# Step orders of two loop bodies given as written lists instead of computed ones

**Profiler page.** One profiled execution on the slowest core, in us unless ns is written; L12 is line 12 of the kernel. 1 busy time (PEld: TensorE's weight loads), 2 busy tenths in 40 slices (PEclk: granted clock), 3 DMA queues, 4 the chain that ended last, 5 costly groups with the idle time before them and its releaser, 6 DMA issues. The chain is left out here.

```text
span 2578.0 us, 51329 instructions
## 1 busy us (share of the span) xinstructions
PE 2069.0 (80%) x14166; PEld 1400.4 (54%) x14166; DVE 1596.0 (62%) x6106; ACT 1358.8 (53%) x2893; POOL 881.0 (34%) x953
## 2 busy tenths in 40 slices
PE   5789999999999999949999656767676676599995
PEld 3456666666666666626665444545545454366663
DVE  3477777777777777736555346565656655355552
ACT  3577888888888888715444332323223232154442
POOL 3111111111111111126777612222231313177776
PEclk8788888888888888869999867676777777699998
DMA  5100000000000000036777511101010100377774
GB/s 199 56 16 15 16 17 17 17 17 17 17 17 17 17 17 17 14 110 155 178 178 169 110 30 32 31 29 33 25 37 25 33 25 25 128 160 176 181 175 81
DMA packets 125947, 168.85 MB, mean 65 GB/s; under 512 B 17288, under 2 KB 93968, under 8 KB 125888
## 3 DMA queue, kind: packets, MB, share of 16 engines
q1 hardware_dynamic: 62400, 122.50, 15.0%
q0 software_dynamic: 51968, 37.26, 9.8%
q10 hardware_dynamic: 11520, 8.39, 1.2%
HBM read 111.96 MB, written 56.12 MB: 65 GB/s over the span
## 5 line engine op out<-in xcount | busy, mean ns | idle before, releaser
L1092 ACT ACTIVATE z<-z,nm 128x256 f32<-128x256 f32 x1024 | 440.2, 500 | 94.1 <-DVE nm L1342 93.8
L1342 DVE CUSTOM_DVE_ANT_0 z<-bank_S,big 128x256 f32<-128x256 f32 x1024 | 378.9, 420 | 166.8 <-PE bank_S L1615 127.8
L961 POOL DMA_INDIRECT sent<-rows,slots x256 | 249.2, 973 | 243.2 <-DVE slots L1425 167.1
L1502 DVE SCALAR_TENSOR_TENSOR both<-both,bank_E 128x512 f32<-128x512 f32 (+1 forms) x228 | 155.5, 682 | 227.1 <-ACT both L1162 226.7
L1031 POOL DMA_INDIRECT out_x<-yo,xs x152 | 236.1, 1553 | 119.8 <-ACT yo L1176 43.5
L1031 POOL DMA_INDIRECT x<-yo,xs x152 | 235.4, 1549 | 119.3 <-DMA x<-yo,xs 43.1
L946 POOL COPY seen<-seen 128x8 f32<-128x8 f32 x32 | 6.1, 189 | 720.2 <-DVE picked L1308 684.1
L1615 PE MATMUL bank_S<-kx,qx 32*128 32x256 f32 x1024 | 207.1, 363 | 34.8 <-DVE nm L1342 31.0
L1696 PE MATMUL bank_E<-xbh,w_gu 128*128 128x512 f32 (+1 forms) x342 | 182.3, 533 | 39.1 <-DMA w_gu<-w_split 26.5
L1615 PEld LDWEIGHTS bank_S<-kx,qx 32*128 32x128 f32 x1024 | 126.4, 207 | 118.3 <-DVE nm L1342 64.4
L1162 ACT ACTIVATE both<-bank_E 128x512 f32<-128x512 f32 (+1 forms) x228 | 137.8, 604 | 95.6 <-PE bank_E L1698 91.6
(11 more groups left out here) (215 smaller groups left out, 4421.5 us busy)
## 6 DMA issues: line engine op xcount, KB each, us to landing
w_gu<-w_split SPq DMA_DIRECT2D x76, 704.0 KB, 5.4
xs<-sent SPq DMA_DIRECT2D x76, 264.0 KB, 2.7
w_dn<-w_split SPq DMA_DIRECT2D x76, 192.0 KB, 5.3
w_split<-w_gu SPq DMA_DIRECT2D x7, 704.0 KB, 3.1
both<-in_w_raw SPq DMA_DIRECT2D x8, 544.0 KB, 4.7
xin<-in_x SPq DMA_DIRECT2D x16, 256.0 KB, 2.7
sent<-rows,slots POOLq DMA_INDIRECT x256
x<-xo ACTq DMA_DIRECT2D x16, 256.0 KB
```

Of the source, the lines that this page charges most:

```text
L961: pool.indirect_dma_start(out=sent, out_offset=bass.IndirectOffsetOnAxis(ap=slots[:, n:n + 1], axis=0), in_=rows[:, k, t, :], in_offset=No ...
L1092: last = act.activation(zt, zt, ACT.Exp, bias=nm[:, n % NM_RING, t:t + 1], scale=-1.0)
L1342: last = dve.tensor_tensor_reduce(z[:, n % Z_RING, t * SEQ:(t + 1) * SEQ], bank[s][:, t * SEQ:(t + 1) * SEQ], bias_a[:, h, P - P * t:P - P ...
L1502: dve.scalar_tensor_tensor(out=a, in0=a, scalar=1.0, in1=in_blocks(q)[0:m, :], op0=ALU.add, op1=ALU.mult).then_inc(ba_ready, 1)
```

**Starting point.**

| | before |
|---|---|
| time, median of 3 runs | 2579.62 us (2575.34 to 2588.03) |
| profiled execution, its own time | 2579.83 us |
| its span in the trace | 2578.0 us |
| PE (TensorE matmul) busy | 2069.0 us, 80% |
| DVE (VectorE) busy | 1596.0 us, 62% |
| ACT (ScalarE) busy | 1358.8 us, 53% |
| POOL (GpSimd) busy | 881.0 us, 34% |

**Task.**

```python
x = x + attn_a(layernorm(x))     # 16 heads of 8, relative-position bias, softmax over 256 keys
x = x + ffn(layernorm(x))        # shared expert + 2 of 7 routed experts, 128 -> 352 -> 128, silu gate
x = x + attn_b(layernorm(x))     # 16 heads of 8; for each position, softmax over the 32 batch rows
x = x + ffn(layernorm(x))

def ffn(x):
    probs = softmax(x @ wr.T + rb)
    scores, idx = top_k(probs, 2);  scores /= scores.sum(-1)
    w = sum(scores[..., None] * one_hot(idx, 7), -2)
    out = expert(x, sg, su, sd)
    for e in range(7):
        out += w[..., e:e+1] * expert(x, rg[e], ru[e], rd[e])
    return out                   # expert(h, g, u, d) = (silu(h @ g.T) * (h @ u.T)) @ d.T
```

**Modification.** The diff:

```diff
--- before.py
+++ after.py
@@ -443,6 +443,54 @@
 ALONE = {k: order(k, steps_attention(k, True), []) for k in "AB"}
 BESIDE = {k: order(k, steps_attention(k, True), steps_experts(), 4) for k in "AB"}
 BESIDE_LAST = {k: order(k, steps_attention(k, False), steps_experts()) for k in "AB"}
+WRITTEN = {
+    "A": {
+        "pe": "scores.0 scores.1 turn2.0 scores.2 scores.3 logits.0 probs.0 probs.1 scores.4 begin.0 gate.0 scores.5 "
+                "scores.6 up.0 probs.2 probs.3 gate.1 probs.4 scores.7 scores.8 mix.0 scores.9 probs.5 scores.10 scores.11 "
+                "probs.6 context.0 probs.7 gate.2 scores.12 up.1 probs.8 scores.13 probs.9 mix.1 scores.14 probs.10 probs.11 "
+                "rank.0 context.1 probs.12 scores.15 scores.16 mix.2 scores.17 probs.13 probs.14 up.2 probs.15 scores.18 "
+                "context.2 scores.19 probs.16 down.0 probs.17 scores.20 mix.3 probs.18 scores.21 scores.22 probs.19 context.3 "
+                "down.1 probs.20 scores.23 scores.24 down.2 probs.21 mix.4 scores.25 probs.22 scores.26 probs.23 context.4 "
+                "end.0 scores.27 probs.24 scores.28 mix.5 probs.25 probs.26 turn1.0 scores.29 probs.27 scores.30 qk.0 "
+                "context.5 probs.28 scores.31 qk.1 probs.29 mix.6 probs.30 context.6 probs.31 v.0 mix.7 spread.0 context.7 "
+                "spread.1 spread.2 spread.3 spread.4 spread.5 spread.6 spread.7",
+        "act": "scores.0 turn2.0 scores.1 scores.2 scores.3 probs.0 gate.0 probs.1 scores.4 route.1 probs.2 probs.3 gate.1 "
+                "scores.5 scores.6 scores.7 probs.4 probs.5 scores.8 probs.6 probs.7 scores.9 scores.10 scores.11 probs.8 "
+                "probs.9 scores.12 probs.10 probs.11 scores.13 probs.12 gate.2 scores.14 scores.15 probs.13 probs.14 "
+                "scores.16 scores.17 probs.15 probs.16 scores.18 scores.19 probs.17 probs.18 scores.20 probs.19 scores.21 "
+                "probs.20 scores.22 sum.0 scores.23 probs.21 scores.24 probs.22 probs.23 scores.25 probs.24 scores.26 "
+                "scores.27 probs.25 turn1.0 probs.26 scores.28 scores.29 probs.27 probs.28 scores.30 scores.31 probs.29 "
+                "probs.30 qk.0 probs.31 qk.1 spread.0 spread.1 spread.2 end.0 spread.3 spread.4 spread.5 spread.6 spread.7",
+        "dve": "scores.0 scores.1 scores.2 scores.3 begin.0 logits.0 route.0 scores.4 route.1 gate.0 scores.5 route.2 up.0 "
+                "scores.6 route.3 scores.7 scores.8 mix.0 scores.9 gate.1 norm1.0 scores.10 norm1.1 scores.11 context.0 "
+                "route.4 scores.12 scores.13 scores.14 mix.1 context.1 scores.15 scores.16 up.1 mix.2 rank.0 scores.17 gate.2 "
+                "scores.18 scores.19 context.2 up.2 scores.20 mix.3 scores.21 scores.22 norm1.2 context.3 norm1.3 scores.23 "
+                "scores.24 norm1.4 norm1.5 scores.25 mix.4 scores.26 context.4 scores.27 norm1.6 end.0 scores.28 mix.5 "
+                "scores.29 context.5 scores.30 scores.31 mix.6 context.6 qk.0 qk.1 mix.7 v.0 context.7 norm2.0 norm2.1 "
+                "norm2.2 norm2.3 norm2.4 norm2.5 norm2.6",
+        "pool": "begin.0 keep.0 tally.0 twin.0 place.0 vmove.0",
+        "sync": "load.0",
+    },
+    "B": {
+        "pe": "bscores.0 bscores.1 turn2.0 logits.0 begin.0 bscores.2 gate.0 gate.1 up.0 bscores.3 up.1 bmix.0 rank.0 "
+                "gate.2 down.0 down.1 up.2 bmix.1 bmix.2 bmix.3 down.2 end.0 bturn.0 turn1.0 bout.0 qk.0 qk.1 v.0",
+        "act": "turn2.0 bscores.0 bscores.1 gate.0 route.1 gate.1 bscores.2 gate.2 bscores.3 sum.0 end.0 bturn.0 turn1.0 "
+                "qk.0 qk.1 v.0",
+        "dve": "bscores.0 bscores.1 begin.0 norm1.0 logits.0 bprobs.0 route.0 norm1.1 route.1 gate.0 route.2 bscores.2 "
+                "route.3 up.0 route.4 gate.1 bprobs.1 bprobs.2 norm1.2 bscores.3 rank.0 up.1 norm1.3 bprobs.3 gate.2 norm1.4 "
+                "up.2 bmix.1 norm1.5 bmix.3 norm1.6 end.0 bout.0 norm2.0 norm2.1 norm2.2 norm2.3 norm2.4 norm2.5 norm2.6",
+        "pool": "begin.0 keep.0 tally.0 twin.0 place.0",
+        "sync": "load.0",
+    },
+}
+
+def written(kind):
+
+    of_experts = {step for step, _ in steps_experts()}
+    words = {e: [w.split(".") for w in t.split()] for e, t in WRITTEN[kind].items()}
+    return {e: [(step in of_experts, step, int(n)) for step, n in words.get(e, [])] for e in FLOW}
+
+BESIDE.update({kind: written(kind) for kind in WRITTEN})
 EXPERTS_ALONE = order("A", [], steps_experts())
 
 def run_passes(engine, name, attention, experts, blocks, before=lambda: None, after=lambda: None):
```

**Effect.** Change in run time: -3.9%.

The changed kernel takes 2480.11 us (median of 4 runs, 2474.39 to 2485.03) against 2579.88 us: ratio 0.9609, 95% interval 0.9573 to 0.9645, 99.8 us less. Its profiled execution took 2485.03 us.

The account below looks back on a forecast made before the run. It took B to be bound by the loop of waits through the shared banks, and A by a nearly full TensorE. B's -49 us and A's -10 us took 2579.6 to 2520 us, with 2465 to 2578 us at 8 in 10.

Parts of the forecast that it names:

- That B carries the change, and A little: Over 14 steady passes of each half, B gives -49 us (-3.5 a pass) and A -10 us (-0.7 a pass).
- The 10 us counted for A: A's turn: seven `spread` steps fill TensorE's 2.50 us wait for `norm2`; -0.7 us a pass, -10 us over 14.
- `mix.7`, said to stand behind both `qk` steps now: A's list on VectorE: the new order puts `mix.7` behind both `qk` steps, set against the filled hole; no separate size.
- That TensorE's list, which put `bmix` ahead of `up.1`, was the cost, worth 4.35 us a pass: Middle of B's loop: TensorE waits 4.35 us because four `bmix` precede `up.1` with the softmax unready; counted as gone.
- 0.4 us a pass for `bturn` and `bout` leaving the middle: Middle of B's loop: a further gain of 0.4 us a pass as `bturn` and `bout` leave that stretch.
- 1.2 us lost at the tail: B's tail: `bout` between `turn1` and `qk`, copied after the output's DMA issue; projections start some 1.2 us later (estimate).
- The sum of -3.5 us a pass: B pass in all: the 4.35 us wait and 0.4 us gained, about 1.2 us lost; -49 us over 14.
- The strongest other way: B's wait only moves, `rank.0` or `down.0` holding up `gate.2`; both tails lose: 31 us, 2611 us; slower at 0.11.
- the main term: Middle of B's loop: TensorE's 4.35 us wait behind `bmix` for the softmax, counted as gone each pass.

**Why the forecast had the right side and too small a size.**

The cause of most of the gain: in B the expert's chain for a chunk, with the routing that its `down` needs (`route` on VectorE, the count `tally` on GpSimd, `rank` on TensorE), stood behind softmax and normalisation work of another chunk in two lists at once, VectorE's and TensorE's; the written lists put it ahead of most of that work in both, and the attention's end behind it. With the single step `route.4` put back behind softmax work in VectorE's list, the changed kernel takes 2537.97 us, which gives back 59 of the 99.8 us: TensorE then waits 4.41 us a pass for the tally instead of 0.95.

- **That B carries the change, and A little.** Right: a B pass went from 44.3 to 37.3 us, 98 us over 14, and fifteen A passes from 957.0 to 955.3 us. The 10 us counted for A, by seven `spread` steps filling TensorE's hole at the pass's turn, did not come. The forecast misread A's lists in two places: three of the seven stood in that place before, and `mix.7`, said to stand behind both `qk` steps now, stood behind them before too. The hole itself went. Over six A passes TensorE had waited 15.2 us for `norm2`, in this row of the waits of before (in all, times, longest), and after the change the row is gone:

```profile
PE bank_Y L1541 <- DVE rows L1272: 15.2, 6, 2.6
```

The time stayed, while TensorE's busy time in A grew by 31.5 us over fifteen passes (872.8 to 904.3 us) at the same granted clock. Why it grew, and what bounds A, stays open.

- **That TensorE's list, which put `bmix` ahead of `up.1`, was the cost, worth 4.35 us a pass.** Wrong as a cause: the failing step is reading a price off an idle time of TensorE. Its releaser, VectorE, was busy for 12.03 of the 12.95 us of that stretch, and the chain of waits ran there. With `up.1` moved ahead of `bmix` on TensorE alone the kernel took 2589.47 us, 8 us more than before. Moving the expert's gate and up steps ahead on TensorE, ScalarE and VectorE was worse still, 2599.72 us; in its trace they push `route.4` back, and `rank` with it.
- **0.4 us a pass for `bturn` and `bout` leaving the middle, 1.2 us lost at the tail.** The tail was right: from `xo`, the expert's last step on VectorE, to the first projection it is 3.46 us before and 4.69 us after, 1.23 us more, behind the output's 1.75 us DMA issue. The projections' first product, before (in the chain; `xo` at 1658.96) and after (in the timeline; `xo` at 1787.00):

```profile
1662.42 0.76 PE bank_E L1572
...
1791.69 0.77 PE L1620 MATMUL bank_E<-brow 8*128 8x512 f32 x1
```

The 0.4 us was too small: moving the attention's end alone (`bturn`, `bout` and `norm2` behind the expert's end) took 2560.57 us, 20.5 us less than before. That is 1.5 us a pass with the tail's loss in it, so some 2.7 us without (estimate).

- **The sum of -3.5 us a pass.** Measured -7.0. What was left out is the routing: the sum counted the gate and up products, and had no term for `route`, `tally` and `rank`, though `down.0` waits for them. That 2480 us still lies in the stated 2465 to 2578 us is in part luck: the main term priced a move that gains nothing alone, and the lists held other moves that the sum did not price.
- **The strongest other way, that the wait only moves, with `rank` or `down` holding up `gate.2`.** That is what partial lists did. With the expert's gate and up steps moved ahead and the attention's end moved back, but not the routing, the stretch from `gate.0` to `up.1` shrank to 5.40 us (5.36 in the changed kernel), the next one grew to 15.24 us (8.79 in the changed kernel), and only 28 of the 100 us came. With `bmix` also put behind `up.2`, which clears TensorE's list alone, the kernel was 15 us slower again; with `route` put ahead instead, which clears VectorE's alone, nothing changed (same ratio, 0.9889). With both, and `rank` earlier too, it took 2514.39 us, 64 us less than before.
- **What stays open.** With two pieces of attention work put into TensorE's gaps of that last kernel it took 2499.11 us, 79 us less than before. The last 20 us were not separated. Nor was the part of the granted clock in the whole gain: in a B pass TensorE's busy time for the same instructions fell from 31.78 to 27.67 us, with the clock up from 0.69 to 0.86, and with `route.4` put back 1.24 of the 3.80 us lost between `up.1` and the last `down` are TensorE's busy time at a lower clock (0.73 against 1.00). The rows show the clock with the pass's length but not as a cause by itself. The order of GpSimd's list, where the change puts `tally` ahead of `twin`, is no rival: with the old order, in the kernel of 2514.39 us, GpSimd stood idle for 12.33 us ahead of `tally`.

**What to carry to other kernels.**

An engine that idles behind a wait in its own list is priced by what released it. Here the releaser was itself busy for 12.03 of the 12.95 us of the stretch, and moving the waiting step alone gained nothing. Where several engines execute fixed lists, look at the longest loop's chain, with every small step that its shared banks need (here a 0.19 us routing step and a count on GpSimd), and try it ahead of other chunks' work in all lists at once. Here each half alone gained nothing or cost time, and the two together, with `rank` moved too, brought 36 us.

**What the runs showed of the hardware.**

The same instruction list took 36.49 us in one pass and 39.74 us in another, at granted clocks of 0.86 and 0.79, with VectorE busy 26.65 us in both. In the changed kernel, too, the shortest pass has the highest clock, 35.75 us at 0.95, and the longest a low one, 37.89 us at 0.82:

```profile
1638.63:1674.38 35.75, 24.66 (x321) 17.45 (x319) 26.70 (x102) 13.34 (x24) 11.61 (x19) 0.95 0.13 37
...
1749.11:1787.00 37.89, 29.04 (x320) 20.80 (x319) 26.69 (x103) 13.48 (x24) 11.59 (x19) 0.82 0.12 35
```

These means mix TensorE's two levels, 1.2 and 2.4 GHz. Within one pass of the kernel of 2499.11 us a matmul of the same product takes 0.63 us at 1699.87 and 0.40 us at 1703.49; the granted clock is 0.50 from 1699.20 to 1701.80 us and 1.00 from 1702.90 to 1704.00 us. That a filled gap raises the clock was not shown.
